# An attention block, a slot mixture of experts and a reading stage on eight cores: the order of the calls, and where three late matrices load

## The diff under test

All four engines' call lists of the first phase are reordered. The low part of wk is made by DVE, no longer by POOL. PE's first filler is 11 plain matmuls of 512 columns, and t1(1) and the later turns move. One home in the order of the piece loads changes place. c_wo, c_wk and c_wv load behind the last piece, with a semaphore each. The last group's down sums go to bank 3, with fillers of another number and place, and the sums of group 2 are turned after the first part of group 3. In the reading stage the value product goes to bank 3 and the order of exponents, biases, turns and reads changes. Pairs of semaphores are joined to one, counted in steps.

```diff
-HOMES = ("free",) * 10 + ("xt0", "wq", "wk", "kq", "q0", "wv", "xt1", "val", ...
+HOMES = ("free",) * 10 + ("xt0", "wq", "wk", "kq", "wv", "xt1", "q0", "val", ...
+DOWN_BANK = (0, 0, 0, 3)
+VP_BANK = 3
...
             sp.dma_start(cq_raw, a["c_wq"]).then_inc(cq_in, 16)
-            sp.dma_start(c_wk, a["c_wk"]).then_inc(late_in, 16)
-            sp.dma_start(c_wv, a["c_wv"]).then_inc(late_in, 16)
-            sp.dma_start(c_wo, a["c_wo"]).then_inc(late_in, 16)
             pieces(PIECES - SLOTS - (RING - 4))
+            sp.dma_start(c_wo, a["c_wo"]).then_inc(c_wo_in, 16)
+            sp.dma_start(c_wk, a["c_wk"]).then_inc(c_wk_in, 16)
+            sp.dma_start(c_wv, a["c_wv"]).then_inc(c_wv_in, 16)
...
# POOL
-            rate1(0); rate1(1); wk_low(0); wk_low(1); rate1(2); wv_low(); rate1(3); q_times_k(0, 0); wo_centre()
-            select_rows(); q_times_k(0, 1); q_times_k(0, 2); q_times_k(0, 3); q_state(0, 0); q_state(0, 1)
+            rate1(0); rate1(1); wv_low(); q_times_k(0, 0); q_times_k(0, 1); wo_centre(); q_times_k(0, 2)
+            select_rows(); q_times_k(0, 3); rate1(2); rate1(3); q_state(0, 0); q_times_k(1, 0); q_state(0, 1)
...
# ACT
-            xn_out(0); x_high(0); xn_out(1); wq_high(0); wq_high(1); x_high(1); wk_high(0); wk_high(1); wv_high()
-            q_out(0, 0); alpha_tanh(); tanh_q(0, 0); xn_out(2); k_out(0, 0); q_out(0, 1); k_out(0, 1); rows_high()
+            xn_out(0); x_high(0); wq_high(0); wq_high(1); xn_out(1); wk_high(0); wk_high(1); x_high(1); alpha_tanh()
+            wv_high(); q_out(0, 0); k_out(0, 0); q_out(0, 1); tanh_q(0, 0); tanh_q(0, 1); k_out(0, 1); q_out(0, 2)
...
# DVE
-            ln1(0); xn_out(0); ln1(1); x_low(0); xn_out(1); wq_low(0); wq_low(1); x_low(1); ln1(2); rates(); ln1(3)
-            centre_rows(); wo_means(); rows_low(); xn_out(2); xn_out(3); fold_queries_out(); x_low(2); m_biases()
+            ln1(0); xn_out(0); ln1(1); x_low(0); xn_out(1); wq_low(0); wq_low(1); wk_low(0); wk_low(1); x_low(1)
+            rates(); ln1(2); ln1(3); wo_means(); centre_rows(); fold_queries_out(); rows_low(); xn_out(2)
...
# PE
-            start_clock(6); t1(0); t1(1); start_clock(8); first_half(0, 0); second_half(0, 0); first_half(1, 0)
-            first_half(0, 1); second_half(1, 0); second_half(0, 1); proj(0, 1, 1); fold_queries(); proj(0, 0, 2)
-            head_sums(0, 0); t1(2); proj(0, 1, 2); proj(0, 0, 3); proj(0, 1, 3); head_sums(0, 1); head_sums(0, 2)
-            fold_weights(); head_sums(0, 3); v_proj(0, 0); sums_turn(0); t1(3); v_proj(0, 1); att_turn(0)
+            start_clock(11); t1(0); start_clock(6); first_half(0, 0); t1(1); first_half(1, 0); first_half(0, 1); second_half(0, 0)
+            second_half(1, 0); second_half(0, 1); proj(0, 1, 1); proj(0, 0, 2); fold_queries(); head_sums(0, 0)
+            proj(0, 1, 2); proj(0, 0, 3); head_sums(0, 1); proj(0, 1, 3); v_proj(0, 0); head_sums(0, 2)
+            fold_weights(); head_sums(0, 3); v_proj(0, 1); sums_turn(0); v_proj(0, 2); t1(2); att_turn(0); t1(3)
...
# DVE, behind the last silu
+                nc.vector.tensor_tensor(c_wo, c_wo, c_mean.unsqueeze(2)..., ALU.subtract).then_inc(c_wo_made, 1)
             silu(2)
             own_low()
-            centre_output()
             gate_out(3)
             silu(3)
             slots_add(2)
+            centre_output()
             slots_add(3)
...
+            def down_last():
+                pe.wait_ge(at_made, GROUPS)
+                down_part(GROUPS - 1, 0)
+                down_turn(GROUPS - 2)
+                keep_clock(8, to=2)
+                down_part(GROUPS - 1, 1)
+                keep_clock(14, to=2)
+                down_part(GROUPS - 1, 2)
+                keep_clock(14, to=2)
+                down_part(GROUPS - 1, 3)
+                keep_clock(4)
+                pe.wait_ge(slots_made, GROUPS)
+                down_turn(GROUPS - 1)
...
# the reading stage: ACT, then PE
-            value_bias()
             f_exponent(0)
-            act.wait_ge(vp_done, 1)
-            nc.scalar.copy(vp.rearrange("p m n -> p (m n)"), bank[4]).then_inc(vp_made, 1)
+            value_bias()
             f_exponent(1)
+            act.wait_ge(vp_steps, 1)
+            nc.scalar.copy(vp.rearrange("p m n -> p (m n)"), bank[VP_BANK]).then_inc(vp_steps, 1)
...
             slot_project(1, c_wv)
-            keep_clock(12, to=6)
+            keep_clock(6, to=6)
+            bias_row(0)
+            keep_clock(6, to=6)
...
             weights_turned(0)
             weights_turned(1)
             read_rows(0)
+            bias_row(1)
             weights_turned(2)
+            read_rows(1)
             weights_turned(3)
-            read_rows(1)
+            bias_row(2)
             read_rows(2)
+            bias_row(3)
             read_rows(3)
```

More of the change, by code:

```diff
@@ L51 @@
 EPS, EPS_OUT = 1e-5, 1e-6
-HOMES = ("free",) * 10 + ("xt0", "wq", "wk", "kq", "q0", "wv", "xt1", "val", "st", "th", "q1", "wo", "scores", "o", "late")
+HOMES = ("free",) * 10 + ("xt0", "wq", "wk", "kq", "wv", "xt1", "q0", "val", "st", "th", "q1", "wo", "scores", "o", "late")
 SLOTS = len(HOMES)
@@ L261, in build @@
         fades_made = sem("fades_made")
[L262 to L266, removed]
+        zt_made, vh_steps, vo_steps, os_done = sem("zt_made"), sem("vh_steps"), sem("vo_steps"), sem("os_done")
+        base_made, os_steps, hs_made, ht_done, hcur_made = (
+            sem("base_made"), sem("os_steps"), sem("hs_made"), sem("ht_done"), sem("hcur_made"))
         piece_used = sem("piece_used")
@@ L273, in build @@
         cq_split, qh_done, qh_made = sem("cq_split"), sem("qh_done"), sem("qh_made")
-        kv_done, vb_bias, kb_made, vb_made, vp_done, vp_made = (
-            sem("kv_done"), sem("vb_bias"), sem("kb_made"), sem("vb_made"), sem("vp_done"), sem("vp_made"))
+        kv_done, vb_bias, kb_made, vb_made, vp_steps = (
+            sem("kv_done"), sem("vb_bias"), sem("kb_made"), sem("vb_made"), sem("vp_steps"))
         f_s_done, f_cen, f_exp, f_norm, f_t_done, f_pt = (
@@ L279, in build @@
             sem("f_y_done"), sem("f_stats"), sem("f_squares"), sem("f_rate"), sem("f_res"))
+        c_wo_made = sem("c_wo_made")
         f_rec, f_norm_second, f_pt_last = sem("f_rec"), sem("f_norm_second"), sem("f_pt_last")
@@ L372, in _ @@
             home_free("xt1")
+            sp.wait_ge(wo_done, BJ)
+            home_free("q0")
             sp.dma_start(rows[0:NS], a["rows"]).then_inc(base_in, 16)
@@ L419, in rate1 @@
                 nc.gpsimd.tensor_tensor(r1[:, 1, mine], m1[:, mine, 0], r1[:, 0, mine], ALU.mult).then_inc(ln1_rate, 1)
[L421 to L425, removed]
             def wv_low():
                 pool.wait_ge(w_hi_made, 5)
-                nc.gpsimd.tensor_tensor(w_lo[2], w_raw[2], w_hi[2], ALU.subtract).then_inc(wkv_lo_made, 1)
+                nc.gpsimd.tensor_tensor(w_lo[2], w_raw[2], w_hi[2], ALU.subtract).then_inc(wv_lo_made, 1)
             def q_times_k(b, c):
@@ L635, in att_high @@
                 act.wait_ge(att_t_done, b + 1)
-                act.wait_ge(row_zero, 1)
+                act.wait_ge(row_zero, 2)
                 wait(act, spread_done, CH * b)
@@ new lines, in _ @@
+            wv_high(); q_out(0, 0); k_out(0, 0); q_out(0, 1); tanh_q(0, 0); tanh_q(0, 1); k_out(0, 1); q_out(0, 2)
+            tanh_q(0, 2); k_out(0, 2); rows_high(); q_out(0, 3); tanh_q(0, 3); k_out(0, 3); v_out(0, 0); m_out()
+            xn_out(2); sums_copy(0); xn_out(3); v_out(0, 1); softmax_exp(0); v_out(0, 2); x_high(2); att_high(0)
+            x_high(3); v_out(0, 3); q_out(1, 0); k_out(1, 0); tanh_q(1, 0); q_out(1, 1); k_out(1, 1); q_out(1, 2)
+            tanh_q(1, 1); k_out(1, 2); q_out(1, 3); tanh_q(1, 2); k_out(1, 3); sums_copy(1); tanh_q(1, 3)
@@ new lines, in _ @@
+            softmax_exp(1); ln2_squares(0); ln2_squares(1); v_out(1, 0); att_high(1); ln3_squares(0); v_out(1, 1)
+            ln3_squares(1); v_out(1, 2); ln4_squares(0); ln4_squares(1); v_out(1, 3); xn2_out(0); xn2_out(1)
+            ln2_squares(2); ln2_squares(3); ln3_squares(2); ln3_squares(3); x2_out(0); ln2_squares(4)
+            ln2_squares(5); ln4_squares(2); ln4_squares(3); slot_exp(0); xn2_out(2); xn2_out(3); pt_out(0)
+            ln3_squares(4); ln3_squares(5); x2_out(1); ln2_squares(6); ln2_squares(7); ln4_squares(4)
@@ L663, in _ @@
+            ln4_squares(5); ln3_squares(6); ln3_squares(7); xn2_out(4); xn2_out(5); slot_exp(1); x2_out(2)
+            ln4_squares(6); ln4_squares(7); pt_out(1); xn2_out(6); xn2_out(7); slot_exp(2); x2_out(3); pt_out(2)
+            slot_exp(3); pt_out(3)
             act.wait_ge(z_done, U)
@@ L683, in down_out @@
                 wait(act, yt_done, g)
-                nc.scalar.copy(ysb, bank[0][:, 0:D]).then_inc(y_out, 1)
+                nc.scalar.copy(ysb, bank[DOWN_BANK[g]][:, 0:D]).then_inc(y_out, 1)
             def own_rows():
@@ L796, in wq_low, with wk_low @@
                                         ALU.subtract).then_inc(wq_lo_made, 1)
+            def wk_low(i):
```

(136 more changed lines are left out.)

51 lines of the change are left out of this document (15 added, 36 removed).

## The program it belongs to

```
x   = x + LN(attn(LN(x)))          # x: (4, 1024, 256)
out = x + LN(ffn(LN(x)))
attn: q, k, v = x@Wq+bq, x@Wk+bk, x@Wv+bv           # 8 heads of 64
      a_t = softmax over heads of sum(q_t*k_t) * 64**-0.5
      state_t = decay*state_(t-1) + (1-decay)*a_t*v_t, decay = sigmoid(alpha)
      LN((q*state + sigmoid(q*aug)) @ Wo + bo) * scale + bias
ffn:  o = slots + MHA(slots, x, x)                   # 16 slots, one per expert
      h = LN(o)*g + b
      o = o + (silu(h@W1+b1) * silu(h@Wg+bg)) @ W2 + b2   # 16 experts, (256,1024) twice, (1024,256)
      MHA(x, o, o)                                   # the reading stage
```

## The kernel as it stood

| what | value |
| --- | --- |
| time, median of 3 runs | 217.55 us (217.26 to 218.59) |
| time of the profiled execution | 219.62 us |
| its span, slowest core | 217.8 us |
| spans of the cores | 212.4 to 217.8 us |
| PE, DVE, ACT, POOL busy | 183.2, 97.4, 78.2, 54.6 us |
| DMA packets | 57.00 MB |
| DMA busy, 40 to 60, 60 to 80, 100 to 120 us | 0.68, 0.62, 0.64 |
| DMA busy, 120 to 140, 140 to 160, 160 to 180 us | 0.99, 0.98, 1.01 |
| first expert matmul | 116.38 us |
| end of the core's last addition | about 215.2 us |

### One profiled run, no edit

The page is one execution under the profiler, slowest core; times in us unless marked ns, Lnnn a source line. Parts: engine busy times, 40 slices in busy tenths (PEclk is TensorE's granted clock), DMA queues, the critical chain, the costliest instruction groups (busy, mean ns, idle before and its releaser), DMA issues.

```text
span 217.8 us, 3519 instructions; the slowest of 8 cores (212.4 to 217.8 us)
## 1 busy us (share of the span) xinstructions
PE 183.2 (84%) x1313; PEld 123.4 (57%) x1313; DVE 97.4 (45%) x267; ACT 78.2 (36%) x183; POOL 54.6 (25%) x89
## 2 busy tenths in 40 slices
PE   1398399999899999799799999999309999899991
PEld 1198177867676886578573333525206255466981
DVE  4558960487349897824336222311233031001743
ACT  2364725646456659874300120110721300000231
POOL 0356743038704846860000000000000000000323
PEclk9999859999999999969999999999755999999999
DMA  4999999998097089999385999999999999970002
GB/s 103 259 312 327 349 355 338 337 345 284 20 305 259 5 251 272 304 355 360 120 287 187 290 298 329 322 360 338 350 339 341 349 349 340 334 290 5 0 0 98
DMA packets 10983, 57.00 MB, mean 262 GB/s; under 512 B 1180, under 2 KB 2974, under 8 KB 4950
## 3 DMA queue, kind: packets, MB, share of 16 engines
q1 hardware_dynamic: 10966, 56.78, 78.3%
HBM read 56.25 MB, written 0.52 MB: 261 GB/s over the span
## 4 chain that ended last, share of the span: by engine, by line
PE 53%; DMA 18%; DVE 8%; SPq 5%; ACT 5%; issue 5%; POOL 4%; POOLq 0%; ACTq 0%; DVEq 0%
DMA slots<-in_experts 15%; PE bank L1138 15%; PE bank L1377 10%; SPq L323 5%; PE bank L1412 4%; PE bank L1227 3%; PE bank L1310 3%; DMA x<-in_x 3%; PE bank L1250 2%; PE bank L1265 2%; PE bank L1208 2%; POOL kq L436 1%; PE bank L1390 1%; POOL small L413 1%; ACT scores.squared L565 1%
## 5 line engine op out<-in xcount | busy, mean ns | idle before, releaser
L1377 PE MATMUL bank<-slots,small 128*1 128x512 f32 x256 | 28.3, 594 | 0.0
L491 POOL TENSOR_TENSOR vb<-small,cst 128x128 f32<-128x128 f32 x2 | 0.8, 412 | 89.4 <-ACT small L741 89.4
L1310 PE MATMUL bank<-cst 128*128 128x128 f32 x143 | 19.4, 278 | 0.5 <-DVE small L1033 0.5
L1310 PEld LDWEIGHTS bank<-cst 128*128 128x128 f32 x143 | 15.8, 143 | 4.6 <-issue 4.5
L1377 PEld LDWEIGHTS bank<-slots,small 128*1 128x1 f32 x256 | 6.1, 84 | 19.7 <-issue 19.5
L413 POOL TENSOR_TENSOR small<-small 128x2 f32<-128x2 f32 (+1 forms) x19 | 12.6, 665 | 15.5 <-DVE small L777 9.3
L1412 PE MATMUL bank<-slots,small 128*1 128x256 f32 x256 | 15.8, 378 | 0.2 <-DMA slots<-in_experts 0.2
L1227 PE MATMUL bank<-wo,q 128*128 128x256 f32 x64 | 15.8, 385 | 0.0
L1138 PE MATMUL bank<-xt,wq 128*128 128x512 f32 (+1 forms) x60 | 15.0, 398 | 0.5 <-ACT kq L535 0.5
L451 POOL TENSOR_TENSOR q<-q,st 128x256 f32<-128x256 f32 (+1 forms) x12 | 11.4, 958 | 12.7 <-DVE st L831 12.7
L1010 DVE COPY spare<-bank 128x512 f32<-128x512 f32 x4 | 2.8, 692 | 25.4 <-PE bank L1377 25.4
(11 more groups left out here) (227 smaller groups left out, 338.7 us busy)
## 6 DMA issues: line engine op xcount, KB each, us to landing
slots<-in_experts SPq DMA_DIRECT2D x47, 1024.0 KB, 20.4
x<-in_x SPq DMA_DIRECT2D x4, 256.0 KB, 7.9
slots<-in_experts SPq DMA_DIRECT2D x2, 512.0 KB, 30.4
wq.raw<-in_wqkv SPq DMA_DIRECT2D x1, 512.0 KB, 7.1
wk.raw<-in_wqkv SPq DMA_DIRECT2D x1, 512.0 KB, 8.6
wv.raw<-in_wqkv SPq DMA_DIRECT2D x1, 512.0 KB, 10.1
wo<-in_wo SPq DMA_DIRECT2D x1, 512.0 KB, 10.8
result<-read SPq DMA_DIRECT2D x4, 128.0 KB, 1.8
```

The source lines that it names most:

```text
L1310: nc.tensor.transpose(bank[to][:, 0:P], ident, ident)
L1377: ins = nc.tensor.matmul(bank[2 * w + n][32 * j:32 * j + 1], hcur[:, part, g * GROUP + j:g * GROUP + j + 1], mats[:, j], start=part == 0, ...
```

## A guess before measuring

PE was taken to bound the first phase, and full DMA engines the time from about 118 us until the last expert piece. 217.55 - 4.5 - 2.2 - 1.3 = 209.5 us, range 206 to 214.5 us.

## Timing with the edit

Faster: a run takes 4.1% less time than it did.

The changed kernel is faster: the ratio of its time to that of the kernel before is 0.959, with a 95% interval of 0.951 to 0.966, or 208.8 us against 217.8 us. The forecast was 209.5 us, in a range of 206 to 214.5 us.

A forecast was written before the change was run, and what follows sets the result against it.

The forecast's parts named there:

- That it moves the end one for one: From about 118 us DMA engines are full until the last expert piece; first-phase savings move the whole expert stage forward.
- The first term: First phase, PE's hole at 23 to 27.5 us and the slow clock behind it: 4.5 us counted of 6.4.
- The mechanism: First phase: the third x block's turn goes behind most first-half projections, so PE has work and should keep its clock.
- Late matrices and last group: End of expert stage: three 256 KB matrices leave the last pieces' way (2.2 us), fillers go (about 0.7 us); 2.2 us counted.
- the centring of the output matrix: Just ahead of the last addition: about 1.6 us of DVE, eating most of the 0.7 us from dropped fillers.
- Reading stage: After the last addition: second exponent no longer waits for the value product's copy; with fewer fillers 1.3 us.
- The way to the other side: First-phase PE waits on DVE or ACT, clock falls, last addition waits for output matrix: 220 us; slower by over 1% 0.05.

The follow-up runs named there:

- three moves on the other engines: Kernel before with wk's low part on DVE, alpha's tanh ahead of wv's high part and the first key projection ahead of the first tanh on ACT: ratio 0.997.

## Review

### Why the prediction was right, and by what sizes

- **The cause.** The kernel became faster because TensorE no longer has a hole at 23 to 27.5 us, nor the slow clock behind it, in the first phase. There it was busy for 0.70 us of 4.50 and then ran 5.50 us at a granted clock of 0.52; after the change it is busy for all of both stretches at 1.00. Over 18 to 38 us idle time and clock took 6.4 us on the median core before and 0.2 us after, and the first expert matmul starts 7.3 us earlier (107.4 instead of 114.6 us). One wait put back into the changed kernel, all else as it is, makes such a hole again: the experts start at 114.2 us, and the kernel takes 0.986 of the time of the kernel before, where the changed one takes 0.959. Not all of the lead is this sum: with single moves the first 4.0 us of it brought 3.0 us, and the last 2.2 us, which went only with all four lists reordered, came with 4.2 us. Of these 1.1 to 1.7 us are explained neither by the sum nor by the clock further on, and stay open.
- **That it moves the end one for one.** The prediction said that from about 118 us the DMA engines are full, so that a lead of the first phase moves the whole expert stage. This held: the DMA share was 0.99 from 120 us on before and after. With the first phase changed alone the cores of die 0 ended 7.5 us earlier; from the first expert matmul to the last addition they took 81.3 us, where they had taken 81.6 us.
- **The first term, mis-sized.** The prediction named the hole (3.8 us) and the clock (2.6 us), and counted 4.5 us of the 6.4, as DVE, ACT and POOL would hold back the rest with chains of their own. It was 7.3 us. In the changed order nothing held it back, since the other lists were moved along: the first products of q and k on POOL start at 17.7 us, where they started at 20.6 us (medians of the cores), and PE is idle for 0.2 us in all from 18 to 38 us. But the caution was not empty. With the turn of the third x block moved alone the experts started only 1.7 us earlier, as PE then waited 2.2 us for those products, and with three moves on the other engines alone 0.6 us.
- **The mechanism, too narrow.** The prediction said that the turn of the third x block stands ahead of the projections, and that moving it behind them gives PE work and keeps its clock. That is one of two steps. The step that failed is that this place alone held PE: with that turn moved alone the experts started 1.7 us earlier, with three moves on the other engines added to it also 1.7 us, and with two value projections moved into the hole left by these 3.1 us. Each left PE idle for 2.3 to 2.8 us between 18 and 38 us, and behind one hole of 2.0 to 2.3 us the clock fell on six cores of eight.
- **Late matrices and last group.** 2.2 us were counted. From the first expert matmul to the last addition the median fell from 82.3 to 80.3 us, 2.0 us. As forecast the centring of the output matrix eats some of it: on the quickest core it ends as the last addition begins, and the median core adds 2.2 us after its last down matmuls start, where it was 1.7 us.
- **Reading stage.** 1.3 us were counted, 0.8 us measured on the five cores whose clock stayed at 1.00. The first read comes 8.5 us after the last addition, where it was 10.1 us; but from the first read to the end it takes 9.3 us, where it was 8.4 us. Of these 0.9 us the reads themselves, now with the third and fourth turns between them, make 0.3 us. That was not counted.
- **The sum.** 4.5 + 2.2 + 1.3 = 8.0 us was near the 9.0 us measured, in part by luck. The first term was 2.8 us too small, the others 0.7 us too large, and of the 10.1 us that the three measured parts make, the median core of the profiled execution kept 9.6 us, as on three of its cores the clock fell in the reading stage, and the slowest core of the two executions behind the ratio 9.0 us. With everything behind the first phase changed alone, the kernel gained 1.5 us (ratio 0.993), not the 2.8 us of the traces. With 7.5 us from the first phase this makes 9.0 us.
- **The way to the other side**, new waits in the first phase with the clock falling there again and the last addition waiting for the output matrix, came true only in its last part, at about 0.4 us. What such a wait would have cost the hole put back into the changed kernel shows: 6.8 us at the start of the experts.

The Trainium skill, page "TensorE: Matmul & The Clock Gate", section "Part 1: The HAM clock gate (the "warmup" mystery)", says that the slow clock is the default and that activity releases it. The traces agree: behind a hole of 3.2 to 3.7 us the granted clock was 0.52 to 0.72 from 27.5 to 33 us on the cores of the kernel before, and it was 1.00 there on all cores when fillers that compute nothing stood in the hole. What PE waits for in the hole is the third x block, which DVE normalises while POOL works. In the kernel before, on core 0:

```profile
24.18 2.40 POOL L440 TENSOR_TENSOR wo<-wo,small 128x1024 f32<-128x1024 f32 x1 [1.55 <-DVE small L923]
...
24.85 3.72 DVE L784 TENSOR_SCALAR wo.xn<-x,small 128x256 f32<-128x256 f32 x2
...
26.83 1.08 PE L1130 MATMUL bank<-cst,wo.xn 128*128 128x128 f32 x4 [3.72 <-issue]
```

Two DVE instructions that take 0.41 us each elsewhere took 3.72 us together, and the turn on PE began 0.25 us after POOL's 2.40 us instruction had ended. The Trainium skill, page "SBUF — State Buffer", section "Who interferes with whom", says that VectorE and GpSimd share a port pair, which a VectorE instruction in a 2-port mode (`tensor_scalar` can be one) and a GpSimd instruction hold in turn, each for its whole length. The trace agrees in size, but no run here separates that port from the rest of the wait.

### What to carry to other kernels

A hole of TensorE in a stage that it bounds costs its own length and then, behind it, the slow clock, here nothing to 3 us for holes of 2.0 to 3.7 us. Count both, by core, as idle time plus busy time times one minus the granted clock. The sum is a guide and not a price: here the start of the next stage moved by 6.8 us for a sum of 5.8 us, but only by 3.0 us for one of 4.0 us. What the start gained reached the end whole, as the next stage is a full stream of DMA that starts on it. Filling the hole that one sees usually uncovers a second one, so look up which engine releases PE next before moving one call; here POOL's products came next, and only lists that were moved together had no hole. Even fillers without any use gained 0.9%, so they are a cheap first test of how much of a hole's cost is clock.

### What the runs showed that was not expected

- With the later turn and three moves on the other engines, the same hole of 2.0 to 2.3 us was followed by a slow clock on six cores and not on two, in one execution of one program, and those two started their experts 1.5 to 4 us earlier (110.4 and 110.7 us against 112.1 to 114.6 us). What such a hole costs differs by core, and the slowest core sets the time.
- 11 plain matmuls of 512 columns as the first filler took 5.03 us, from 3.98 us on, so the first turn starts at 8.8 us instead of 6.5 us (core 0). It cost nothing: the first projection started at 12.3 us instead of 12.5 us, since it waits for the low part of wq.
- The changed kernel waits for DMA at the last pieces with less filler, and on cores 1, 6 and 7 of the profiled run the clock fell to 0.50 for part of the reading stage, which took them 20.5, 21.8 and 19.1 us instead of 17.7 us. This came with the change behind the first phase: with that alone the clock fell there on four cores, and the stage took them 19.1 to 19.7 us; in the kernel before, and with the first phase changed alone, it stayed at 1.00 on all eight until after the reads. Whether the fewer fillers or the other order bring it on was not tried.
